# Keys and values inside the layer's program, and the interpolation's subtraction on VectorE

## What was changed

`context_phase` is gone. Its work moves into `layer_phase`: keys and values are made with the first chunk's front between their products, the keys' transposes come after the eight products, and the second batch entry's key tiles, part of the values and the output weights are finished beside the first chunk's attention. The tensors of the old phase find other places in memory. In layer 1 the subtraction of the interpolation's ends goes from GpSimd to VectorE, and at the turn of a chunk the low part of the tile before is made earlier. The core of the diff:

```diff
-def context_phase(nc, pre, w, ident, norm, place, wq, wd, keys):
-
...
+        split_at = dict(ctx=MIDDLE + 13 * T2, wk=LATE + 2 * T8, wv=LAST, wq=0, wd=LAST)
+        hi_of, lo_of_w = ({x: at(f"{x}_{y}", split_at[x] + T8 * i, [P, KT * D], F32R)
+                           for x in ("ctx", "wk", "wv")} for i, y in enumerate(("hi", "lo")))
+        for i, x in enumerate((hi_of, lo_of_w)):
+            x["wq"], x["wd"] = wq[i], wd[i]
...
+        HALF = KT * D // 2
+        pieces = [("ctx", 0, HALF), ("wk", 0, HALF), ("wk", HALF, 2 * HALF), ("ctx", HALF, 2 * HALF),
+                  ("wv", 0, 2 * HALF), ("wq", 0, 2 * HALF), ("wd", 0, 2 * HALF)]
...
+            load_part(0, "ctx", 0)
+            load_part(1, "wk")
+            load_part(2, "ctx", 1)
             load(0)
-            sp.dma_start(p_main[:, :, :, :].rearrange("p a j (h c) -> p (a j h) c", c=P)[:, 0:2 * KT, :],
-                         w["pick"]).then_inc(consts_in, 16)
+            sp.dma_start(kv_rows[:, 0, :], w["bk_rows"]).then_inc(k_rows_in, 16)
+            load_part(3, "wv")
...
                 load_masks(0)
-            load_residual(0)
+                sp.wait_ge(kv_ps, 4)
+                sp.dma_start(v_rows[:, 0, :], w["v_scale_rows"]).then_inc(v_norm_in, 16)
+                sp.dma_start(v_rows[:, 1, :], w["v_bias_rows"]).then_inc(v_norm_in, 16)
             load(1)
+            sp.wait_ge(kv_ps, 8)
+            load_part(5, "wd")
             if norm:
...
+            nc.gpsimd.memset(keys.tail_hi[:, :, :, :, :].bitcast(F32), 0.0).then_inc(kv_zeroed, 1)
+            nc.gpsimd.memset(keys.tail_lo[:, :, :, :, :].bitcast(F32), 0.0).then_inc(kv_zeroed, 1)
+            nc.gpsimd.memset(keys.v_tail[:, :, :, :], 0.0).then_inc(kv_zeroed, 1)
+            nc.gpsimd.memset(keys.bd[:, :, :, :, :].bitcast(F32), 0.0).then_inc(kv_zeroed, 1)
...
-            def slope_of(u):
-                pool.wait_ge(ends, 2 * (u + 1))
-                nc.gpsimd.tensor_tensor(at_next[u % 2][:, :], at_next[u % 2][:, :],
-                                        at_grid[u % AB][:, :], ALU.subtract).then_inc(slope, 1)
...
+            def kv_rstd_of(u):
+                pool.wait_ge(kv_agg, u + 1)
+                nc.gpsimd.tensor_scalar(kv_rstd[:, u:u + 1], kv_mv[:, u, 1:2], HEAD_LN_EPS, None,
+                                        ALU.add).then_inc(kv_eps, 1)
+                pool.wait_ge(kv_eps, u + 1)
+                nc.gpsimd.tensor_tensor(kv_rstd[:, u:u + 1], kv_rstd[:, u:u + 1], minus_half[:, 0:1],
+                                        ALU.pow).then_inc(kv_rs, 1)
...
+            def split_hi(i):
+                name, a, b = pieces[i]
+                act.wait_ge(part_in[(0, 1, 1, 2, 3, 4, 5)[i]], 16)
+                nc.scalar.activation(hi_of[name][:, a:b], raw_of[name][:, a:b], ACT.Copy).then_inc(s_hi, 1)
...
+            def k_out_of(b):
+                if norm:
+                    act.wait_ge(k_col_done, 1)
+                for t in range(KT):
+                    act.wait_ge(kT_ps, b * KT + t // 2 * 2 + 2)
+                    src = kT_bank(b, t)[:, (t % 2) * 256:(t % 2) * 256 + KPAD]
+                    if norm:
+                        nc.scalar.activation(k_all[:, b, t, :], src, ACT.Identity,
+                                             scale=k_col[:, 0, t:t + 1],
+                                             bias=k_col[:, 1, t:t + 1]).then_inc(k_out, 1)
+                    else:
+                        nc.scalar.activation(k_all[:, b, t, :], src, ACT.Copy,
+                                             scale=float(DH) ** -0.5).then_inc(k_out, 1)
+
+            def k_hi_of(b):
+                act.wait_ge(k_out, KT * b + KT)
+                nc.scalar.activation(keys.hi[:, b, :, :], k_all[:, b, :, :], ACT.Copy).then_inc(k_hi, 1)
+
+            def k_bd_of(b, js):
+                act.wait_ge(kv_zeroed, 4)
+                act.wait_ge(k_out, KT * b + KT)
+                for j in js:
+                    nc.scalar.activation(keys.bd[own_rows[j], b, :, j, :], k_all[own_rows[j], b, :, 0:KEYS],
+                                         ACT.Copy).then_inc(bd_done, 1)
+                    nc.scalar.activation(keys.tail_hi[own_rows[j], b, :, j, :],
+                                         k_all[own_rows[j], b, :, P:KPAD], ACT.Copy).then_inc(bd_done, 1)
+
+            def v_tail_of(b):
...
+            for i in range(6):
+                split_hi(i)
             xT_front(0, range(KT))
-            if norm:
+            pick_front()
+            k_out_of(0)
+            k_bd_of(0, (0, 1))
+            if norm:
+                act.wait_ge(zeroed, n_zero)
+                k_bd_of(0, (2, 3))
+                k_hi_of(0)
+                k_out_of(1)
+                v_tail_of(0)
                 q_front_norm(0, range(KT))
             else:
-                q_front(0, range(KT))
+                q_front(0, (0,))
+                k_bd_of(0, (2, 3))
+                k_hi_of(0)
+                q_front(0, (1,))
+                k_out_of(1)
+                v_tail_of(0)
+                q_front(0, (2, 3))
+            k_hi_of(1)
+            k_bd_of(1, range(GH))
+            act.wait_ge(pick_done, 2)
             for it in range(NCH):
                 more = it < last
...
-            def gelu(u):
+            def gelu_parts(u):
                 s = u % 2
                 dve.wait_ge(gridded, u + 1)
                 nc.vector.scalar_tensor_tensor(full[s][:, :], grid[s][:, :], ROUND_256 - ROUND_4,
                                                full[s][:, :], ALU.add, ALU.subtract)\
                     .then_inc(dist, 1)
+                dve.wait_ge(ends, 2 * (u + 1))
+                nc.vector.tensor_tensor(at_next[s][:, :], at_next[s][:, :], at_grid[u % AB][:, :],
+                                        ALU.subtract).then_inc(slope, 1)
+
+            def gelu_sum(u):
+                s = u % 2
                 dve.wait_ge(dist, u + 1)
                 dve.wait_ge(slope, u + 1)
                 nc.vector.scalar_tensor_tensor(at_next[s][:, :], full[s][:, :], HALF_STEP,
@@ -989,6 +948,10 @@
                                                at_grid[u % AB][:, :], ALU.mult, ALU.add)\
                     .then_inc(added, 1)
 
...
+            def split_lo(i):
+                name, a, b = pieces[i]
+                dve.wait_ge(s_hi, i + 1)
+                nc.vector.tensor_tensor(lo_of_w[name][:, a:b], raw_of[name][:, a:b],
+                                        hi_of[name][:, a:b].bitcast(F32), ALU.subtract).then_inc(s_lo, 1)
+
+            def kv_evict(u):
+                if u == 0:
+                    dve.wait_ge(k_rows_in, 48 if norm else 16)
+                if u == 4:
+                    dve.wait_ge(v_rows_in, 16)
+                dve.wait_ge(kv_ps, u + 1)
+                nc.vector.tensor_tensor(kv_to(u), kv_bank(u), kv_rows[:, u // 4, :], ALU.add)\
+                    .then_inc(kv_bias, 1)
+                if norm:
+                    dve.wait_ge(kv_bias, u + 1)
+                    nc.vector.bn_stats(kv_stats[:, u, :], kv_to(u)).then_inc(kv_st, 1)
+                    dve.wait_ge(kv_st, u + 1)
+                    nc.vector.bn_aggr(kv_mv[:, u, :], kv_stats[:, u, :]).then_inc(kv_agg, 1)
...
+            for i in range(4):
+                split_lo(i)
             norm_stats(0)
+            split_lo(4)
+            kv_evict(0)
             norm_apply(0)
+            kv_evict(1)
+            kv_evict(2)
+            split_lo(5)
+            kv_evict(3)
+            xT_front(0)
             dve.wait_ge(consts_in, n_consts)
-            xT_front(0)
-            if norm:
+            if norm:
+                for u in range(4):
+                    k_normalise(u)
+                for u in range(4, 7):
+                    kv_evict(u)
+                v_normalise(0)
+                v_normalise(1)
+                kv_evict(7)
                 q_rows_front(0, range(QT))
                 q_norm_stats(0)
+                dve.wait_ge(kv_zeroed, 4)
+                k_lo_of(0)
                 q_norm_apply(0)
+                norm_stats(1)
             else:
-                q_front(0, range(KT))
-            norm_stats(1)
+                for u in range(4, 8):
+                    kv_evict(u)
+                norm_stats(1)
+                dve.wait_ge(kv_zeroed, 4)
+                q_front(0, (0, 1))
+                k_lo_of(0)
+                q_front(0, (2, 3))
             if norm:
                 mask_front(0)
                 maskT_front(0)
@@ -1045,6 +1076,8 @@
...
                     if f and m == 0:
-                        gelu(u - 1)
+                        gelu_parts(u - 1)
+                        rounded_lo(u - 2)
+                        gelu_sum(u - 1)
+                    if f and m == 1:
                         rounded_lo(u - 2)
                     round_hidden(u)
-                    if u >= 4 and not (f and m == 0):
+                    if u >= 4 and not (f and m < 2):
                         rounded_lo(u - 2)
                     if turn:
```

(131 more changed lines are left out.)

254 lines of the change are left out of this document (66 added, 188 removed).

## What the kernel has to compute

```python
# both layers
x = x + tanh(g_xattn[l]) * xattn(layernorm(x), ctx)
x = x + tanh(g_ffn[l]) * ffn(layernorm(x))
# xattn: keys and values of 154 context rows
k = ctx @ Wk + bk;  v = ctx @ Wv + bv          # layer 1: k = LN(k) * s + b, v = LN(v) * s + b
scores = q @ k.T / sqrt(32);  probs = softmax(scores);  out = (probs @ v) @ Wo + bo
# ffn of layer 1
h = round256(h @ w1 + b1)
h = interp(h, X, Y)                            # X: -4 to 4 in steps of 0.25
out = round256(round256(h) @ w2 + b2)
```

## The kernel as it stood

| what | before |
|---|---|
| time, median of 3 runs | 2660.64 us (2657.85 to 2664.16) |
| profiled execution: its own time, span | 2657.86 us, 2656.0 us |
| TensorE matmul busy | 2458.3 us, 93% |
| VectorE busy | 1460.5 us, 55% |
| ScalarE busy | 1075.9 us, 41% |
| GpSimd busy | 507.8 us, 19% |
| granted TensorE clock, mean | 0.969 of full |

### One profiled run, no edit

How to read it: one execution, slowest core, us unless ns; L and a number is a source line. 1 busy time by engine, 2 the same in 40 slices (tenths; PEclk the granted TensorE clock), 3 DMA queues, 4 the chain that set the end, 5 groups by cost and what they waited for, 6 DMA issues and landing times.

```text
span 2656.0 us, 32104 instructions
## 1 busy us (share of the span) xinstructions
PE 2458.3 (93%) x12864; PEld 1848.9 (70%) x12864; DVE 1460.5 (55%) x2222; ACT 1075.9 (41%) x1734; POOL 507.8 (19%) x407
## 2 busy tenths in 40 slices
PE   4799999999999999996479999999889999999997
PEld 3557666688888888885355666565668778778876
DVE  4456556432222222222555565554688889888887
ACT  3243444432222222222223333334466656666664
POOL 1011211250000000001102111111642223222221
PEclk8799999999999999998699999999999999999999
DMA  3001211421100110002200111121400100101000
GB/s 133 32 17 58 86 49 64 143 83 48 48 16 32 48 48 17 32 32 104 85 29 29 61 61 61 61 77 63 156 24 32 34 31 32 48 17 48 32 28 21
DMA packets 87940, 140.91 MB, mean 53 GB/s; under 512 B 4848, under 2 KB 27760, under 8 KB 87792
## 3 DMA queue, kind: packets, MB, share of 16 engines
q1 hardware_dynamic: 87792, 138.87, 15.3%
HBM read 105.30 MB, written 33.55 MB: 52 GB/s over the span
## 4 chain that ended last, share of the span: by engine, by line
PE 21%; DVE 20%; ACT 4%; issue 4%; DMA 1%; POOL 0%; ACTq 0%; DVEq 0%
PE l_lay_bank L69 8%; DVE l_at_at_grid L988 5%; DVE l_at_at_next L984 4%; DVE l_at_full L979 3%; PE l_lay_score L69 3%; DVE l_at_h_lo L994 2%; ACT l_at_at_grid L758 2%; DVE l_at_y_at L1016 2%; ACT l_at_grid L744 1%; PE l_lay_score L1214 1%; DVE l_at_full L972 1%; PE l_lay_values L1275 1%; PE l_lay_score L1256 1%; PE l_lay_score L1262 1%; PE l_lay_score L1216 1%
## 5 line engine op out<-in xcount | busy, mean ns | idle before, releaser
L69 PE MATMUL l_lay_score<-l_at_tw_hi,l_at_h_hi 128*128 128x512 f32 x1024 | 405.7, 396 | 31.6 <-DVE l_at_h_lo L994 31.6
L69 PE MATMUL l_lay_score<-l_at_tw_hi,l_at_h_lo 128*128 128x512 f32 x1024 | 401.1, 392 | 0.0
L69 PE MATMUL l_lay_score<-l_at_tw_lo,l_at_h_hi 128*128 128x512 f32 x1024 | 401.0, 392 | 0.0
L69 PE MATMUL l_lay_bank<-l_at_xTf_hi,l_at_tw_hi 128*128 128x512 f32 x1024 | 400.0, 391 | 0.0
L69 PE MATMUL l_lay_bank<-l_at_xTf_hi,l_at_tw_lo 128*128 128x512 f32 x1024 | 398.5, 389 | 0.0
L69 PE MATMUL l_lay_bank<-l_at_xTf_lo,l_at_tw_hi 128*128 128x512 f32 x1024 | 398.4, 389 | 0.0
L964 DVE TENSOR_TENSOR l_at_h_lo<-l_at_full,l_at_h_hi 128x512 fp32r<-128x512 f32 x128 | 98.0, 766 | 482.1 <-ACT l_at_h_hi L737 482.1
L590 POOL TENSOR_TENSOR l_at_at_next<-l_at_at_next,l_at_at_grid 128x512 f32<-128x512 f32 x128 | 186.3, 1456 | 512.6 <-ACT l_at_at_next L753 512.6
L732 ACT ACTIVATE l_at_full<-l_lay_bank,l_at_lay_b 128x512 f32<-128x512 f32 x128 | 88.4, 690 | 464.4 <-PE l_lay_bank L69 464.4
L69 PEld LDWEIGHTS l_lay_score<-l_at_tw_hi,l_at_h_hi 128*128 128x128 f32 x1024 | 193.7, 189 | 81.5 <-DVE l_at_h_lo L994 42.1
L69 PEld LDWEIGHTS l_lay_score<-l_at_tw_hi,l_at_h_lo 128*128 128x128 f32 x1024 | 193.6, 189 | 41.0
(11 more groups left out here) (186 smaller groups left out, 4227.6 us busy)
## 6 DMA issues: line engine op xcount, KB each, us to landing
stream<-l_at_xg SPq DMA_DIRECT2D x24, 1024.0 KB, 4.3
l_at_x_in<-stream SPq DMA_DIRECT2D x24, 1024.0 KB, 5.6
l_at_xg<-stream SPq DMA_DIRECT2D x24, 1024.0 KB, 5.6
l_at_tw_raw<-in_l_w SPq DMA_DIRECT2D x64, 256.0 KB, 5.9
l_at_x_in<-in_x SPq DMA_DIRECT2D x8, 1024.0 KB, 6.5
l_at_xg<-in_x SPq DMA_DIRECT2D x8, 1024.0 KB, 5.4
out<-l_at_xg SPq DMA_DIRECT2D x8, 1024.0 KB, 4.3
l_at_maskT_in<-in_maskT SPq DMA_DIRECT2D x8, 512.0 KB, 4.5
```

What stands on the lines that cost most here:

```text
L69: done = nc.tensor.matmul(out, lhs[a], rhs[b], start=first and n == 0, stop=last and n == len(passes) - 1)
```

## Measured

Run time went down by 3.4%.

| | before | after |
|---|---|---|
| time, median of the runs timed together | 2662.40 us | 2570.64 us (2569.34 to 2572.08) |
| ratio, 95% interval | | 0.9655 (0.9643 to 0.9668) |
| span of the profiled execution | 2656.0 us | 2570.2 us |

What follows compares the result with a forecast made beforehand. TensorE, 93% busy, was taken to set the time, so its idle time counted. Layer starts (33 + 34 = 67 us) plus 8 us in layer 1's feed-forward made 75 us: 2585.6, forecast as 2586 us, range 2568 to 2608.

Steps and rivals of the forecast that it cites:

- Last value bias to first query matmul: Layer starts: gaps of 33.0 and 42.8 us shrink to 3 us of key transposes, plus 5 us inside products; 25 and 35 us out.
- 4 given back for VectorE's load: Layer 1's start: VectorE carries more in the front and leftovers fall into its first chunk; 4 us lost.
- TensorE starts 3 us sooner: Both layer starts: splitting the first weights in halves starts TensorE about 3 us sooner in each layer.
- The second chunk's statistics: Layer 0's start: these statistics leave the way to the first maxima, gaining 5 us.
- The starts' sum, 67 us: Both layer starts together: 33 us gained in layer 0 and 34 us in layer 1.
- The feed-forward, 8 us: Layer 1's feed-forward: of 31.6 us that TensorE waits for the low part, 8 come back, mostly at chunk turns.
- The price on VectorE: Layer 1's feed-forward: the added subtraction costs VectorE about 0.7 us a tile; a faster last interpolation step wins back 0.5.
- The other side: Layer 1's feed-forward: GpSimd not the cause, VectorE pays 0.70 us in 128 tiles, 90 us; 2684 us; chance of slower 0.02.

## Afterwards

### Why the prediction was right, and which of its terms were not

The forecast was 2586 us (2568 to 2608), and 2570.6 was measured, 2.6 us inside the lower bound. The direction and the mechanism at the layer starts were right; the feed-forward's term was three times too small. That the time fell inside the range is partly luck: the starts brought 7.5 us less than forecast, and had they brought all of it, about 2563 us would have been measured, below the range.

**The main cause.** The gain comes mostly from the two layer starts, 59.5 of 85.8 us: the first chunk's load and normalisation now run beside the key and value products, and the tail of the keys beside the query products. With both put back in the old order, inside the one program, the kernel took 2621.0 us, 50.4 us more. The tail alone put ahead of the queries cost 21.7 us. The load and front put behind the products cost 30.5 us, against a kernel in which only the transposes stood there. Removing the boundary between the two programs, starting TensorE sooner and all else of that change together make what is left, 2660.4 (before, timed beside it) - 2621.0 - 26.5 (the feed-forward) = 12.9 us, about 3 of them in layer 0 and 10 in layer 1; its parts were not separated.

**Last value bias to first query matmul: 25 and 35 us out.** This gap shrank from 33.0 to 3.2 us in layer 0 and from 42.8 to 1.5 us in layer 1, but part of that went into the products ahead of it. The prediction left two things on TensorE. The transposes in the middle of the products cost 5.2 us in layer 0, as estimated (5 us), and 9.0 us in layer 1; the key transposes cost 3.4 us in each (3 estimated). With TensorE's earlier start included, the first query matmul came 26.8 us sooner in layer 0 and 32.3 within layer 1; forecast were 28, and 38 less 4 given back for VectorE's load.

**TensorE starts 3 us sooner.** It did: its first matmul came at 13.66 us in place of 16.49, and in layer 1 9.7 us after the phase's first load in place of 12.6. The second chunk's statistics, moved off the way to layer 0's first maxima, were put at 5 us; from the first query matmul to the first maximum that layer took 5.4 us less.

**The starts' sum, 67 us.** The first maxima came 32.2 us sooner in layer 0 and 32.7 within layer 1, for 33 and 34 forecast. But 3.7 and 1.8 us of that were lost by the last attention or feed-forward stores, leaving 59.5. Part of the miss is the place of the first chunk's transposes. The prediction counted their cost there, 5 us, but did not ask whether they would cost less elsewhere; with the transposes behind all eight products the kernel took 2564.7 us, 5.9 us less. Between the products TensorE waited 2.8 us in layer 0 and 6.3 us in layer 1 for a VectorE that had eviction and weight splits first, and came back at half clock. Of the 3.7 us lost in layer 0, 2.4 were lost by the first attention store, and 1.4 between the seventh and the last. In both places the granted clock was lower: 0.92 for 0.96 before in the stretch of 60 to 100 us after the first maximum, and 0.98 for 1.00 in the 77 us around the last two attention stores. Why it was lower was not tested.

**The feed-forward, 8 us.** This is the term that failed: 26.5 us were measured. The prediction priced the subtraction ("pays about 0.7 and wins back 0.5 a tile") and expected 8 of the 31.6 us of waits for the low part back, "mostly at chunk turns", but it gave the turn's new order no term of its own. With the subtraction back on GpSimd the kernel lost only 7.3 us; with the old order at the turn it lost 16.4. Per chunk, 92.64 us became 90.21 by the order alone, 91.73 by the subtraction alone, and 89.21 by both. At the turn TensorE needed a low part that VectorE, by its order, made only after it had rounded the tile that TensorE was just finishing (1.45 us), and one that it made only after an interpolation (0.75 us). That wait repeated with the same length at every turn, so removing its cause gave all of it back: in six chunks TensorE waited 17.1 us before (13.2 for low parts, 3.9 for the transposed stream) and not at all after. The 15.0 us of waits for low parts that are left lie in the first chunk and in the last one.

**The price on VectorE.** Here the reasoning held, and the outcome was better than forecast. The subtraction costs 684 ns, and the last interpolation step fell from 1229 to 692 ns. A third effect was missed: a rounding of the output that took 1520 ns on average with GpSimd at work takes 420 ns. Over six chunks VectorE's busy time fell from 471.9 to 457.6 us although it does one operation more for each tile. The three effects make half of that fall (65.7 us more, 46.3 and 26.4 us less); the other half was not traced.

**The other side.** The prediction's strongest rival was that GpSimd does not cause the slow form of the last interpolation step, and that VectorE becomes the limit at 2684 us. But GpSimd did cause it: the steps in a stretch of 450 us take 692 ns on average with GpSimd out of the way, and 1173 ns with the subtraction back on it.

The total, 75 us forecast for 85.8 between the profiled executions (about 92 by the timed runs), hides two errors that partly cancel: 7.5 us too much for the starts and 18.5 us too little for the feed-forward.

### What to carry to other kernels

A preparation phase in front of a pipelined phase is worth merging for what it lets run beside TensorE, not for the barrier: look for the loads and element-wise chains at either side of the boundary, and price each as the wait that it ends. Keep dense products in one piece when what would be put between them depends on a busy engine; here the insertion cost its wait and a restart at half clock. Where a software pipeline shortens its distance, as at the turn of a chunk, write down the order of each in-order engine around it: a wait of a microsecond or two that repeats with one length at every turn may come from an order rather than from a lack of time. Here it did, and a new order removed it without any added work.

### What the runs showed of the hardware

VectorE and GpSimd hold each other up on tensors in SBUF, and the wait is shown as busy time. In the timeline of before, VectorE's L988 and GpSimd's subtraction were ready together:

```profile
2217.23 0.69 DVE L984 SCALAR_TENSOR_TENSOR l_at_at_next<-l_at_full,l_at_at_next 128x512 f32<-128x512 f32 x1
2217.95 1.81 DVE L988 SCALAR_TENSOR_TENSOR l_at_at_grid<-l_at_at_next,l_at_at_grid 128x512 f32<-128x512 f32 x1
2217.93 1.29 POOL L590 TENSOR_TENSOR l_at_at_next<-l_at_at_next,l_at_at_grid 128x512 f32<-128x512 f32 x1 [2.43 <-ACT l_at_at_next L753]
```

GpSimd ran from 2217.93 for 1.29 us, and VectorE's step, 0.69 us alone, was recorded for 1.81 us. In the next lines VectorE's step began 0.25 us ahead of GpSimd's operation: the step is recorded for 0.69 us, and GpSimd's operation for 1.59 us. The rounding that VectorE starts 0.36 us into it is recorded for 1.52 us, and after the change for 0.42 us:

```profile
2208.12 0.69 DVE L988 SCALAR_TENSOR_TENSOR l_at_at_grid<-l_at_at_next,l_at_at_grid 128x512 f32<-128x512 f32 x1
2208.73 1.52 DVE L1016 TENSOR_SCALAR l_at_y_at<-l_at_y_at 128x512 f32<-128x512 f32 x1
2208.37 1.59 POOL L590 TENSOR_TENSOR l_at_at_next<-l_at_at_next,l_at_at_grid 128x512 f32<-128x512 f32 x1 [3.95 <-ACT l_at_at_next L753]
```

```profile
2137.37 0.42 DVE L979 TENSOR_SCALAR l_at_y_at<-l_at_y_at 128x512 f32<-128x512 f32 x1
```

The Trainium skill, "SBUF — State Buffer", section "SBUF: two separate sides", says that the port pair shared by VectorE and GpSimd is "an exclusive lock, not a bandwidth split", and that whichever starts first keeps it for its whole instruction. The traces agree: 1.81 us is about GpSimd's 1.29 and VectorE's 0.69 one after the other. The mean of 1229 ns over the span is thus a mixture of forms from 0.69 to 1.82 us, and moving GpSimd's subtraction away made it 700 ns.

A gap in TensorE's work can cost more than its length, since what follows may begin at half clock. Value products that follow the other products at once are recorded at 0.39 us each from the first, at a granted clock of 1.00. Behind 6.3 us of waiting and eight transposes the first ones take 0.78 and 0.63 us, at a granted clock of 0.50 from 1247.71 to 1249.14 us; behind 2.8 us of waiting in layer 0 it was 0.50 from 31.52 to 34.22 us. The waits of 0.75 and 1.45 us at the turns of the feed-forward had no such effect: over the six chunks that hold them the granted clock was 1.00.
